# Epsilon enters the variance through the aggregated statistics instead of an addition on GpSimd

**Profile.** One profiled execution on the slowest core, in us unless ns is written; L12 is line 12 of the kernel. 1 busy time (PEld: TensorE's weight loads), 2 busy tenths in 40 slices (PEclk: granted clock), 3 DMA queues, 4 the chain that ended last, 5 costly groups with the idle time before them and its releaser, 6 DMA issues.

```text
span 209.1 us, 5533 instructions; the slowest of 8 cores (207.9 to 209.1 us)
## 1 busy us (share of the span) xinstructions
PE 180.7 (86%) x1921; PEld 123.7 (59%) x1921; DVE 143.8 (69%) x639; ACT 147.6 (71%) x527; POOL 21.1 (10%) x62
## 2 busy tenths in 40 slices
PE   7999899889889979999989877799699998798870
PEld 3566566456656766676657464465399676456550
DVE  0376897679997996867688868896340597466432
ACT  3169995079988996999998531887189599249920
POOL 8000112000111101000000242101100000100011
PEclk9999999999999999999999999999999999999999
DMA  5999999999200000000000000000000000000000
GB/s 104 302 297 252 238 224 304 354 339 343 97 2 3 0 5 0 3 0 5 2 3 3 0 2 0 2 3 5 0 0 3 0 0 3 2 0 3 2 0 24
DMA packets 3488, 15.30 MB, mean 73 GB/s; under 512 B 640, under 2 KB 2176, under 8 KB 2560
## 3 DMA queue, kind: packets, MB, share of 16 engines
q1 hardware_dynamic: 3456, 14.90, 24.5%
HBM read 14.83 MB, written 0.07 MB: 71 GB/s over the span
## 4 chain that ended last, share of the span: by engine, by line
PE 44%; DVE 22%; ACT 18%; issue 9%; POOL 5%; POOLq 0%; DVEq 0%; ACTq 0%
ACT probs L1265 13%; PE turned L973 8%; PE scores L954 8%; PE chain_ps L1015 6%; DVE probs L1362 6%; PE mixed L993 5%; PE turned L898 4%; ACT probs_t L1277 4%; POOL rstd L888 3%; PE scores L1015 2%; DVE stats L1386 2%; DVE X L1413 2%; PE scores L1148 2%; PE turned L1150 2%; PE scores L939 2%
## 5 line engine op out<-in xcount | busy, mean ns | idle before, releaser
L1265 ACT ACTIVATE probs<-probs,minus_max 128x256 f32<-128x256 f32 (+1 forms) x176 | 85.6, 490 | 19.0 <-DVE minus_max L1362 18.9
L973 PE MATMUL turned<-ident_in,probs 128*128 128x128 f32 x336 | 49.3, 279 | 3.9 <-ACT probs L1265 2.3
L973 PEld LDWEIGHTS turned<-ident_in,probs 128*128 128x128 f32 x336 | 36.4, 141 | 14.2 <-issue 9.4
L1277 ACT ACTIVATE probs_t<-turned 128x512 f32<-128x512 f32 (+1 forms) x62 | 33.7, 562 | 2.6 <-PE turned L973 2.4
L1265 ACT ACTIVATION_READ_ACCUMULATOR probs<-probs,minus_max 128x1 f32 x176 | 33.8, 192 | 0.0
L898 PE MATMUL turned<-filler 128*128 128x384 bf16 x117 | 27.8, 351 | 1.2 <-POOL filler L859 1.2
L1362 DVE CUSTOM_DVE_ANT_0 probs<-scores,bias 128x256 f32<-128x256 f32 x64 | 23.5, 419 | 5.6 <-PE scores L954 5.5
L884 POOL TENSOR_TENSOR variance<-moments,eps 128x1 f32<-128x1 f32 x21 | 4.0, 192 | 166.2 <-DVE moments L1388 166.2
L1373 DVE COPY probs_t<-turned 128x512 f32<-128x512 f32 (+1 forms) x26 | 17.6, 677 | 2.7 <-PE turned L973 2.5
L1362 DVE CUSTOM_DVE_ANT_0 probs<-scores,zeros 128x256 f32<-128x256 f32 x48 | 17.6, 417 | 2.1 <-PE scores L954 2.1
L898 PEld LDWEIGHTS turned<-filler 128*128 128x128 bf16 x117 | 11.9, 106 | 8.4 <-issue 3.7
(11 more groups left out here) (227 smaller groups left out, 278.3 us busy)
## 6 DMA issues: line engine op xcount, KB each, us to landing
bias<-in_bias SPq DMA_DIRECT2D x4, 2048.0 KB, 31.4
w_l<-in_w_l SPq DMA_DIRECT2D x2, 1024.0 KB, 14.0
rows<-in_rows SPq DMA_DIRECT2D x1, 1728.0 KB, 15.8
rows<-in_rows SPq DMA_DIRECT2D x1, 448.0 KB, 6.6
w_l<-in_w_l SPq DMA_DIRECT2D x1, 384.0 KB, 14.7
w_l<-in_early SPq DMA_DIRECT2D x1, 320.0 KB, 5.2
w_l<-in_early SPq DMA_DIRECT2D x1, 192.0 KB, 3.5
w<-in_w SPq DMA_DIRECT2D x1, 192.0 KB, 17.4
```

The costliest lines, as they stand in the source:

```text
L973: last = pe.transpose(turned[:, half, q * S + c * P:q * S + (c + 1) * P], probs[gi % 2][:, 2 * half + q, c * P:(c + 1) * P], ident[:, :])
L1265: last = act.activation(out, out, ACT.Exp, bias=minus_max_of(a, s, m, slice(pos, pos + 1)), scale=-1.0, accum_out=sums[s][:, head(a, m, po ...
L1277: act.activation(kept_part(probs_t[gi % 2][:, part * 512:(part + 1) * 512], a, s), kept_part(turned[:, part, :], a, s), ACT.Copy).then_inc ...
```

**Timings so far.**

- median of 3 runs: 210.94 us (210.7 to 211.28)
- profiled execution, its time: 210.94 us
- profiled execution, span of the slowest core: 209.1 us
- granted TensorE clock, all cores: 0.994 to 0.999 of full speed
- TensorE busy: 180.7 us (86%)
- ScalarE busy: 147.6 us (71%)
- VectorE busy: 143.8 us (69%)
- GpSimd busy: 21.1 us (10%)
- chain that ended last: PE 44%, DVE 22%, ACT 18%, issue 9%, POOL 5%

**Reference program.**

```python
def layer_norm(x, g, b, eps):
    m = jnp.mean(x, axis=-1, keepdims=True)
    v = jnp.mean(jnp.square(x - m), axis=-1, keepdims=True)
    return (x - m) * jax.lax.rsqrt(v + eps) * g + b
```

**Modification.** The statistics of a tile get a third triple (count, mean, count times variance) behind the two that the statistics instruction writes: count 0, mean 0, and 128 times epsilon. The aggregate then runs over nine elements instead of six, and its variance holds epsilon already. GpSimd no longer adds; it waits for the aggregate and takes the power. The triples are filled once at the start. The last norm, with its other epsilon, has a slot of its own. The path REDO, which this data does not enter, keeps the old arithmetic. The strings of the orders and of the fillers are other ones.

```diff
-TAKE_TENSOR1 = "100100201104011001001100000100301010110000000010000331010011011000100212201011410021200300002112010132111010001100140110001010121210220021010000000000000100002001100030000101"
+TAKE_TENSOR1 = "000100201004011000001110000100301010110000000010000310210221011000000110110000002021200300002112000131211001101100140100001010121200111020010000000000000100002001000031100001"
...
 FILLERS1 = (
-    "0060016013032000001000000003010000002000000000000000252000604000000000000000000000000000000200000000"
-    "0000000000010000000000000000000000000000000000000000000000000000000000000000001020100000310370002000000"
-    "000000000061243")
+    "0060016004100000000000000030000000001000000000000000242000503000000000000000000000000000000000000000"
+    "0000000000000000000000000000000000000000000000000000000000000000000000000000010000000200260002000000"
+    "000000010041152")
 FILLERS3 = (
-    "000003300100000000000000001004231020000000000000008201")
+    "000003000000000000000000001003120300000000000000006101")
...
-        stats = [sb(f"stats{i}", [P, 6]) for i in range(TILES)]
+        stats = sb("stats", [P, TILES + 1, 9])
...
+            pool.memset(stats[:, :, 6:8], 0.0).then_inc(stats_filled, 1)
+            pool.memset(stats[:, 0:TILES, 8:9], P * 1e-5).then_inc(stats_filled, 1)
+            pool.memset(stats[:, TILES, 8:9], P * 1e-6).then_inc(stats_filled, 1)
...
-                    eps = 1e-6 if st.name == "ff2 l3c" else 1e-5
                     pool.wait_ge(sig[f"variance_ready{st.lane}"], st.norm)
-                    pool.tensor_tensor(variance[st.lane][:, :], moments[st.lane][:, 1:2], eps_column[eps][:, :], ALU.add)\
-                        .then_inc(eps_added, 1)
-                    norms += 1
-                    pool.wait_ge(eps_added, norms)
-                    pool.tensor_tensor(rstd[st.lane][:, :], variance[st.lane][:, :], minus_half[:, :], ALU.pow)\
+                    pool.tensor_tensor(rstd[st.lane][:, :], moments[st.lane][:, 1:2], minus_half[:, :], ALU.pow)\
                         .then_inc(sig[f"step_done{st.lane}"], 1)
...
-                link(dve.bn_stats(stats[s][:, :], src))
+                small_eps = st.name == "ff2 l3c"
+                of = TILES if small_eps else s
+                link(dve.bn_stats(stats[:, of, 0:6], src))
                 dve.memset(spacer[:, :], 0.0)
-                dve.bn_aggr(moments[s][:, :], stats[s][:, :]).then_inc(sig[f"variance_ready{s}"], 1)
+                if ph != REDO and st.norm == 1:
+                    dve.wait_ge(stats_filled, 3)
+                dve.bn_aggr(moments[s][:, :], stats[:, of, 0:6 if ph == REDO else 9])\
+                    .then_inc(sig[f"variance_ready{s}"], 1)
```

More of the change, by code:

```diff
@@ L619 @@
 KEPT3 = "DDDADDDA"
-TAKE_TENSOR1 = "100100201104011001001100000100301010110000000010000331010011011000100212201011410021200300002112010132111010001100140110001010121210220021010000000000000100002001100030000101"
-TAKE_SCALAR1 = "1000000033001102201100022000040201000520000111011000010000000000000002050000100000000301002000022006455030010055000100533020004000000001221000001000040000002000020022220022011022210003000033000000101111110113111131111100000000000000000500000003"
-TAKE_VECTOR1 = "005400200111101111001111000001000000001110044133020100000000000000055000000000022220032220122111211111120100001040000111103000000101110011000000111300000000222201220100000000000101111111122222010333022222220101000000000008000003000004000102222102002"
@@ L623 @@
-TAKE_TENSOR3 = "000012201120110200110220000030101001011"
-TAKE_SCALAR3 = "00000040000002000030000000000000002000001003"
-TAKE_VECTOR3 = "0002222222201110002000000011100000050000000001"
+TAKE_TENSOR1 = "000100201004011000001110000100301010110000000010000310210221011000000110110000002021200300002112000131211001101100140100001010121200111020010000000000000100002001000031100001"
+TAKE_SCALAR1 = "1000000002220100100000000000040201000533000111011000010000000000000030000002000000000301000004400004043330000005400000533020004000000001221000011000000001410000020022220020111022100003000002200002001111110141111411111100000000000000000500000003000000000000001"
@@ L626 @@
+TAKE_VECTOR1 = "00540000220110111110111100000100000000111004133022010000000000000006000000000033022043022233022100010000111000004000011110300000010111020010000011112111100022220122200000000000010111111131222201033023222222010100000000000800000300000400010222210203"
+TAKE_TENSOR3 = "000012201122000210110220000001001100011"
+TAKE_SCALAR3 = "0000004000000000003000000000000000200000000001"
+TAKE_VECTOR3 = "0002222222201111102011000011100000000002201"
 FILLERS1 = (
-    "0060016013032000001000000003010000002000000000000000252000604000000000000000000000000000000200000000"
@@ L628 @@
-    "0000000000010000000000000000000000000000000000000000000000000000000000000001020100000310370002000000"
-    "000000000061243")
+    "0060016004100000000000000030000000001000000000000000242000503000000000000000000000000000000000000000"
+    "0000000000000000000000000000000000000000000000000000000000000000000000000000010000000200260002000000"
+    "000000010041152")
 FILLERS3 = (
-    "000003300100000000000000001004231020000000000000008201")
+    "000003000000000000000000001003120300000000000000006101")
@@ L749, in build @@
         values_cleared = sem("values_cleared")
-        eps_added = sem("eps_added")
+        stats_filled = sem("stats_filled")
         consts_cast = sem("consts_cast")
@@ L874, in _ @@
             pool.tensor_tensor(row("l1_bo2"), row("l1_bo2"), row("l1_b1"), ALU.add).then_inc(side_bias_ready, 1)
-            norms = 0
             for ph, plan in ((1, PLAN1), (3, PLAN3)):
@@ L1394, in moments_of @@
                 if ph == REDO:
-                    eps = 1e-6 if st.name == "ff2 l3c" else 1e-5
+                    eps = 1e-6 if small_eps else 1e-5
                     total, root = variance[s][:, :], rstd[s][:, :]
```

**Predicted.** The prediction took a chain through all engines as the bound, none over 86% busy. It took 2.7 us for norms and 0.6 us for fillers off 210.9 us, giving 207.6 us, range 205.9 to 209.8.

**After the run.** Faster: a run takes 1.3% less time than it did.

The kernel after takes 208.05 us (207.95 to 208.33, 4 runs) against 210.82 us (210.68 to 211.28) of the kernel before on the same chip: ratio 0.9867, 95% interval 0.9848 to 0.9886. The profiled execution took 207.99 us; its cores span 204.7 to 206.1 us, mean 205.4, against 207.9 to 209.1, mean 208.4, before.

What follows compares the result with a forecast made beforehand.

Steps and rivals of the forecast that it cites:

- A norm saves 0.27 us: In each layer norm on the chain, start of GpSimd's epsilon add to start of its power: 0.27 us removed.
- the larger aggregate: VectorE's aggregate of 0.19 us in each norm takes three more elements, at most 0.02 us more each.
- The centring: On VectorE, starting beside the add: its 0.375 us stays shorter than the power's 0.56 us.
- How many norms count: Of 21 norms, 12 on the chain plus the last: 3.5 us; about four before 80 us may lose half; 2.7 us kept.
- Fillers give 0.6 us, orders nothing: Filler matmuls on TensorE: dropping those that overran may give 0.6 us more; new orders counted as nothing.
- 11.2 us for 32 fillers: On TensorE, some 32 of 117 filler matmuls go, 11.2 us of its time at 0.351 us each.
- The way to end slower: TensorE's clock falls in a norm stretch with fewer fillers, doubling some 5 us of matmuls: about 212.5 us; slower 0.07.

**Why the prediction was right in its direction and range, and where its terms were off.**

**Main cause.** The measured 2.8 us (210.82 to 208.05) come mostly from the missing addition: a norm's way from the aggregate to the power fell from 0.53 to 0.27 us. With epsilon alone changed, in the old orders and with the old fillers, the kernel took 208.85 us, a ratio of 0.9906 to before, 1.8 to 2.0 us of the 2.8. The new orders and fillers give the remaining 0.8 us, and only together with the missing addition: by themselves they made the kernel slower, 212.6 us. On the three cores whose clock held in that run they were worth nothing (mean span from first to last instruction 208.3 us, against 208.4 before); the loss is that of TensorE's clock on the five others.

**A norm saves 0.27 us.** Right: 0.26 us by the two chains, with the larger aggregate, which costs 14 ns more (191 against 177), under the 20 ns allowed. The centring did not become the longer branch; the next step on VectorE still waits for the power.

**How many norms count: the step that failed.** The prediction counted the twelve norms of the chain and the last one, let four early ones count half, and kept 2.7 us. Epsilon alone gave 1.8 us of time and 2.1 us of span (first to last instruction, mean of the cores). Read from the start of the power of each of the 21 norms, which both kernels pass in the same order, the early norms gave at most 0.1 us instead of 0.5: the eighth power started 0.29 us earlier, of which 0.25 us is its own missing add. From the 11th to the 16th it gained 1.07 us, which is four adds and not five or six. Between the 16th and the 18th, 0.1 us was lost again. The last norms gave their 0.25 us each. Here the chain's count of norms was too high: it goes through a norm even where another path is nearly as long.

A nearer count stood in the trace of the kernel before: who waited for the power (line 888, core 4; us of waiting, times).

```profile
  DVE X L1413: 3.6, 8
  DVE Z L1413: 0.5, 1
  DVE O L1413: 0.5, 1
```

The same with epsilon alone changed:

```profile
  DVE X L1414: 1.5, 6
  DVE Z L1414: 0.3, 1
  DVE O L1414: 0.3, 1
```

VectorE waited for 10 of the 21 powers, 4.6 us in all, and of these waits only one, of 0.18 us, lies in the eight early norms; in the other norms it had work of its own to do. Without the add it waits 8 times, 2.1 us in all. The waits shrank by 2.5 us, the mean span by 2.1.

What an early norm is worth also depends on the orders. In the new orders, putting the add back in the eight early norms cost 1.1 us of time and 0.8 us of mean span while the clock held, where the old orders had given nearly nothing for taking it out. The waits say the same. With the new orders and fillers and the add, on core 0, whose clock held, VectorE waited 12 times for the power, 5.3 us in all, three times in the early norms (0.18, 0.18 and 0.52 us); in the kernel after it waits 9 times, 2.4 us in all. The difference is 2.9 us, as is that of the spans (208.3 against 205.4 us). The missing add is thus worth some 2.1 us of span in the old orders and 2.9 us in the new ones.

**Fillers give 0.6 us, orders nothing.** The sum of both was near, 0.8 us; its split is not shown to be. In the new orders the fillers of before cost 1.3 us of time and 1.5 to 1.7 us of span as long as the clock holds, but four of them then stood out of place, on the chain. The new orders with those fillers are 0.6 us slower than the old orders (mean span of cores whose clock held, 206.9 against 206.3 us). The old orders with the new fillers were not run. The prediction's 11.2 us for 32 fillers was the time of one, 0.351 us, taken 32 times; they overlap, three in a row take 0.49 us (first row below), and TensorE's busy time fell by 7.8 us in all.

0.5 us of the fillers' gain lies in one stretch, which holds the start of L3. The chain there before, on core 4:

```profile
164.96 0.49 PE turned L898 x3
165.45 1.10 PE scores L954 x8
166.56 0.57 PE mixed L1107 x2
167.13 0.59 PE turned L898 x3
167.72 1.06 PE scores L954 x8
```

and after, on the same core:

```profile
163.36 0.49 PE turned L895 x3
163.85 1.12 PE scores L951 x8
165.10 0.42 DVE probs L1359
165.57 2.09 ACT probs L1262 x8
```

Three fillers stood ahead of the second group of scores, which had nothing to wait for; without them the chain no longer goes through that group. Between the 18th and the 19th power (146 to 181 us) the kernel after gained 0.50 us more than the kernel before with epsilon alone changed, and giving the old fillers back to the kernel after lost 0.49 us there. It gained 0.23 us more between the 19th and the 20th; with the old fillers and the clock held only 0.01 us of that was lost, so it is not the fillers' there, and no run shows what it is.

**The way to end slower.** The prediction named a falling clock after the loss of fillers, and priced it at 212.5 us. It did not happen in the kernel after: all eight cores read full speed in every stretch up to 200 us, where TensorE's work is nearly over. It happened when the add was back: 212.6 us with the add in all norms (in the profiled execution three falls on each of three cores, one on each of two), and 209.86 us with the add in the early norms alone, where the clock fell at 66 us on four cores. Two fillers put back at that place removed the fall (209.15 us). So at that place the fillers suffice only for the shorter norms, and the two parts of the change are not independent; for the other falls no fillers were put back.

The stretches of 2 us that lie wholly inside a fall read a granted clock of 0.50 (1.2 GHz), those outside 1.00 (2.4 GHz). The Trainium skill, page "TensorE: Matmul & The Clock Gate", section "Part 1: The HAM clock gate", says that the gate knows only half and full rate and that activity is what lifts it; by that rule, intermediate readings such as 0.66 are averages over time, and the traces agree with it.

**What to carry to other kernels.**

An operation of one column on the way between two engines costs its duration and a hand-over (0.20 and 0.07 us here); folding a constant into an input that the neighbouring instruction reads anyway costs 14 ns. Count such a gain where the next engine is seen to wait for the operation, and as nearly nothing where that engine has other work; the chain alone named 13 norms, the waits 10. Milestones that both kernels pass in the same order show afterwards which is which. Orders that leave less work beside the operation raise its worth. Where idle matmuls hold the clock, judge them together with the gaps they fill: those in a stretch where the scores waited for nothing cost some 0.5 us here, and a gap longer by 0.33 us let the clock fall on half of the cores.

**What the runs showed of the hardware.**

- A gap of 0.33 us more, with gaps of 0.37 and 0.68 us behind it, was enough for TensorE's clock to fall to its lower level on four of eight cores, and the other four of the same execution kept it. The device time is that of the slowest core, so one such core sets it.
- Sixteen score matmuls of one attention took 1.15 us at full clock and 1.34 to 2.06 us on the four cores where the clock fell at or within them. In an earlier attention it was 1.03 us, and 1.84 to 1.92 us on the four cores where the clock fell there.
- The aggregate of the statistics with a third triple of count 0 took 191 ns, over the two triples that hold data 177 ns. The power of one column took 550 ns on GpSimd, the add 192 ns.
